# Expert layers: places turned into token numbers by TensorE, rows gathered tile by tile, weights loaded by SyncE

### What is the reference?

```python
# layer 0: 8 experts, one per token (the nearest centroid)
y = down_w[e] @ glu(up_w[e] @ rms_norm(h));  x = x + h + y
# layer 1: 8 experts, the best 2 of each token, and one shared expert for all
y = sum_k share_k * (w2[e_k] @ swiglu(w1[e_k] @ h + b1, w3[e_k] @ h + b3) + b2[e_k])
x = x + y + shared(h)
# layer 3: 6 experts, the best 2 of each token
y = sum_k share_k * (W2[e_k] @ gelu(W1[e_k] @ h + b1[e_k]) + b2[e_k]);  x = x + y
```

### What does the change do?

Rows are no longer scattered. SyncE stores the normalised rows to DRAM in token order in two halves. VectorE builds, for each group of 128 pairs, a 128x128 matrix that marks the column of each pair in its tile, and TensorE multiplies it with the pairs' names (token number and target row), which accumulates a table: for each sorted tile and row the token and the target. GpSimd then gathers rows tile by tile with the tokens, and stores outputs with the targets. SyncE reads the expert of a tile into a register and loads the weights with plain DMAs at that address. In layer 3 the output bias comes with the down weights and is added where the output tile is copied out; the gate product is gone. The filler matmuls ahead of the loops are fewer.

```diff
 # Places
+    def mark_columns(self, dve, columns):
+        N = K * NT
+        dve.wait_ge(self.named, 1)
+        step(nc.vector.tensor_tensor(self.held[:, :, 0:T], bcast(self.core.numbers[:, 0:T], 1, N), bcast(place, 2, T), ALU.is_le))
+        nc.vector.reduce_sum(self.count_held[:], self.held[:, :, 0:T], AX.X)
+        step(nc.vector.tensor_tensor(self.of_tile[:], self.held[:, :, 0:T], self.held[:, :, 1:T + 1], ALU.subtract))
+        for k in range(K):
+            tiles = slice(k * NT, (k + 1) * NT)
+            for m in range(K):
+                nc.vector.tensor_tensor(self.marked[:, tiles, m, :], self.of_tile[:, tiles, :], bcast(self.names[:, k, m, :], 2, T), ALU.mult)
+        step(nc.vector.scalar_tensor_tensor(self.column[:], self.count_held[:], -float(P), place, ALU.mult, ALU.add))
+        for n in range(N):
+            nc.vector.tensor_scalar(columns[:, n, 0:P], self.core.columns, self.column[:, n:n + 1], None, ALU.is_equal).then_inc(self.column_done, 1)
+    def find_tensor(self, pe, columns):
+        for n in range(N):
+            pe.wait_ge(self.column_done, n + 1)
+            done = nc.tensor.matmul(PS[:, 5, 0:self.K * self.T], columns[:, n, 0:P], self.marked[:, n].rearrange("p m i -> p (m i)"), start=(n == 0), stop=(n == N - 1))
+        done.then_inc(self.found, 1)
+    def find_rows(self, dve):
+        dve.wait_ge(self.found, 1)
+        step(nc.vector.tensor_scalar(self.found_row[:], tokens, -1.0, 0.0, ALU.add, ALU.max))
+        nc.vector.tensor_copy(self.token_row[:], self.found_row[:]).then_inc(self.tokens_found, 1)
...
+        nc.vector.tensor_copy(self.target_row[:], self.found_row[:]).then_inc(self.targets_found, 1)
 # SortedExperts
+    def load(self, sp, rows, rows_done):
+        for half in range(2):
+            tiles = slice(4 * half, 4 * half + 4)
+            sp.wait_ge(rows_done, 4 * half + 4)
+            sp.dma_start(self.rows_dram.rearrange("(t p) d -> p t d", p=P)[:, tiles, :], rows[:, tiles, 0:D]).then_inc(self.rows_stored, 16)
+        down_read = self.down_done if self.kind == "glu" else self.out_copied
+        sp.wait_ge(places.done, 1)
+        for i in range(T):
+            j = (S + i) % RING
+            row = self.core.nc.values_load(places.weight_row[0:1, i:i + 1], engines=[mybir.EngineType.SP],
+                                           skip_runtime_bounds_check_because="the number of the expert is clamped to the last one on VectorE")
+            if i >= RING:
+                sp.wait_ge(self.hidden_done, S + i - RING + 1)
+            sp.dma_start(self.slots[j][:, 0:self.up_width], up_dram[bass.ds(row, P), :]).then_inc(self.up_in[j], 16)
+            if i >= RING:
+                sp.wait_ge(down_read, S + i - RING + 1)
+            sp.dma_start(self.slots[j][:, self.up_width:], down_dram[bass.ds(row, P), :]).then_inc(self.down_in[j], 16)
+    def move_rows(self, pool):
+        def gather(i):
+            j = (S + i) % RING
+            if i >= RING:
+                pool.wait_ge(self.flipped, i - RING + 1)
+            nc.gpsimd.indirect_dma_start(self.rows_in[j][:], None, self.rows_dram, at(ap=places.token_row[:, i:i + 1], axis=0)).then_inc(self.rows_loaded[j], 16)
+        def store(i):
+            j = (S + i) % RING
+            pool.wait_ge(self.out_copied, S + i + 1)
+            nc.gpsimd.indirect_dma_start(self.out_dram, at(ap=places.target_row[:, i:i + 1], axis=0), self.out[j][:], None).then_inc(self.stored[j], 16)
+        pool.wait_ge(self.rows_stored, 32)
+        pool.wait_ge(places.tokens_found, 1)
+        for i in range(RING):
+            gather(i)
+        pool.wait_ge(places.targets_found, 1)
+        for i in range(RING, T):
+            gather(i)
+            if i >= RING + 2:
+                store(i - RING - 2)
+        for i in range(T - RING - 2, T):
+            store(i)
 # l0_feed_forward, TensorE
             ex.places.tensor(pe, gate, gate_done)
-            core.keep_busy(7, 54)
-            pe.wait_ge(ex.places.done, 1)
+            core.keep_busy(7, 10)
+            ex.places.find_tensor(pe, ex.gathered)
+            core.keep_busy(7, 8)
             ex.tensor(pe, XT)
 # l1_feed_forward, between the tiles of the shared expert, TensorE and VectorE
+                elif n == 4:
+                    ex.places.find_tensor(pe, ex.gathered)
...
+                elif n == 3:
+                    ex.places.mark_columns(dve, ex.gathered)
+                elif n == 4:
+                    ex.places.find_rows(dve)
 # l3_feed_forward, TensorE and VectorE
             core.keep_busy(0, 15)
-            pe.wait_ge(ex.places.done, 1)
-            bias.tensor(pe, gate, weighed, b2)
-            core.keep_busy(7, 32)
+            ex.places.find_tensor(pe, ex.gathered)
+            core.keep_busy(7, 8)
             ex.tensor(pe, core.HT)
...
-            ex.places.vector(dve, (first, second))
+            ex.places.place_rows(dve, (first, second))
+            ex.places.place_weights(dve)
+            ex.places.mark_columns(dve, ex.gathered)
+            ex.places.find_rows(dve)
             dve.wait_ge(odds_done, 1)
```

More of the change, by code:

```diff
@@ L26 @@
 LAYERS = list(range(12))
-EXPERTS = {2: (8, 3072, 0), 5: (9, 5136, D), 11: (6, 2052, 0)}
+EXPERTS = {2: (8, 3072, 0), 5: (9, 5136, D), 11: (6, 2052, D)}
 SHARED = 5
@@ L46, in __init__ @@
         self.partition = self.consts[:, 2 * P + NT * NT + 24:2 * P + NT * NT + 25]
+        self.columns = self.consts[:, 2 * P + NT * NT + 25:]
         self.eps = self.sb("eps", [P, 3])
@@ L87, in arena, with after_slots @@
         return Arena(self, layer)
+def after_slots(layer):
+    if layer not in EXPERTS:
+        return 0
+    n, width, extra = EXPERTS[layer]
+    return 2 * width + (extra if layer == SHARED else 2 * extra)
 class Arena:
     def __init__(self, core, layer):
-        self.mem, self.at = core.weights[layer % 2], 2 * EXPERTS[layer][1] + EXPERTS[layer][2] if layer in EXPERTS else 0
+        self.mem, self.at = core.weights[layer % 2], after_slots(layer)
     def take(self, *shape):
@@ L113, in load_weights @@
     w, mem = core.dram[f"pack{layer}"], core.weights[layer % 2]
[L114 to L117, removed]
+    at = after_slots(layer)
     sp.dma_start(mem[:, at:at + w.shape[1]], w).then_inc(core.weights_in[layer], 16)
     if layer == SHARED:
+        n, width, extra = EXPERTS[layer]
         for part, columns in (("up", slice(0, width - 4 * D)), ("down", slice(width - 4 * D, width))):
@@ L705, in __init__ @@
         self.places = sb("places", [P, NT, E])
-        self.place, self.place_row = sb("place", [P, choices, NT]), sb("place_row", [P, choices, NT], mybir.dt.uint32)
+        self.place = sb("place", [P, choices, NT])
         self.ended, self.expert = sb("ended", [P, T, E]), sb("expert", [P, T])
         self.weight_row = sb("weight_row", [P, T], mybir.dt.uint32)
-        self.counted, self.placed, self.done = core.sem(f"{name}_counted"), core.sem(f"{name}_placed"), core.sem(f"{name}_weights_placed")
+        self.counted, self.done = core.sem(f"{name}_counted"), core.sem(f"{name}_weights_placed")
+        N = choices * NT
+        self.held, self.count_held, self.column = sb("held", [P, N, T + 1]), sb("count_held", [P, N]), sb("column", [P, N])
+        self.of_tile, self.marked = sb("of_tile", [P, N, T]), sb("marked", [P, N, choices, T])
+        self.names = sb("names", [P, choices, choices, NT])
+        self.laps = (T + RING - 1) // RING
+        self.nobody = sb("nobody", [P, self.laps, RING])
+        self.found_row = sb("found_row", [P, T])
+        self.token_row, self.target_row = sb("token_row", [P, T], mybir.dt.uint32), sb("target_row", [P, T], mybir.dt.uint32)
+        self.named, self.column_done, self.found = core.sem(f"{name}_named"), core.sem(f"{name}_column_done"), core.sem(f"{name}_found")
+        self.tokens_found, self.targets_found = core.sem(f"{name}_tokens_found"), core.sem(f"{name}_targets_found")
     def tensor(self, pe, chosen, chosen_done):
@@ L746, in place_rows @@
             step(nc.vector.reduce_sum(self.place[:, k, :], self.before[:], AX.X))
-        nc.vector.tensor_copy(self.place_row[:], self.place[:]).then_inc(self.placed, 1)
     def place_weights(self, dve):
@@ L757, in place_weights, with name_rows @@
         step(nc.vector.tensor_scalar(self.expert[:], self.expert[:], float(E - 1), float(P), ALU.min, ALU.mult))
-        step(nc.vector.tensor_scalar(self.expert[:], self.expert[:], self.core.partition, None, ALU.add))
         nc.vector.tensor_copy(self.weight_row[:], self.expert[:]).then_inc(self.done, 1)
         dve.wait_ge(self.done, 1)
-    def vector(self, dve, choices):
-        self.place_rows(dve, choices)
-        self.place_weights(dve)
+    def name_rows(self, pool):
+        nc, K, numbers, partition = self.core.nc, self.K, self.core.numbers, self.core.partition
+        pool.wait_ge(self.core.consts_in, 16)
+        nc.gpsimd.memset(self.held[:, :, self.T:], 0.0)
+        for k in range(K):
```

(86 more changed lines are left out.)

36 lines of the change are left out of this document (4 added, 32 removed).

### Where does the old version spend its time?

The page is one execution under the profiler, slowest core; times in us unless marked ns, Lnnn a source line. Parts: engine busy times, 40 slices in busy tenths (PEclk is TensorE's granted clock), DMA queues, the critical chain, the costliest instruction groups (busy, mean ns, idle before and its releaser), DMA issues. The chain is left out here.

```text
span 2120.1 us, 43320 instructions
## 1 busy us (share of the span) xinstructions
PE 1886.2 (89%) x16952; PEld 1459.2 (69%) x16952; DVE 1092.1 (52%) x2733; ACT 800.4 (38%) x2306; POOL 627.4 (30%) x686
## 2 busy tenths in 40 slices
PE   7998879989999899779999979997688899987886
PEld 6887558964677656669999857775444577655675
DVE  6775771154166437845555545556743655274211
ACT  3662250122156424314333325553501666435131
POOL 2321213510044302350233203332202466222463
PEclk9999878999999999989999989998799999997899
DMA  2223035944034110042799541111012355101386
GB/s 105 62 67 46 3 126 193 331 149 149 19 101 101 47 51 2 31 152 115 267 331 328 219 161 47 47 47 41 2 50 71 107 155 156 36 3 51 126 283 216
DMA packets 116400, 243.44 MB, mean 115 GB/s; under 512 B 26720, under 2 KB 75392, under 8 KB 109568
## 3 DMA queue, kind: packets, MB, share of 16 engines
q1 hardware_dynamic: 85696, 117.80, 18.6%
q0 software_dynamic: 21744, 122.16, 15.9%
q10 hardware_dynamic: 8784, 1.05, 0.4%
HBM read 214.69 MB, written 23.13 MB: 112 GB/s over the span
## 5 line engine op out<-in xcount | busy, mean ns | idle before, releaser
L78 PE MATMUL PS<-consts 128*128 128x256 f32 x546 | 134.9, 403 | 28.0 <-PEq L84 12.9
L78 PEld LDWEIGHTS PS<-consts 128*128 128x128 f32 x546 | 108.9, 202 | 49.9 <-issue 23.1
L1956 POOL TENSOR_TENSOR l1x_probs<-l1x_probs,l1x_total 128x512 f32<-128x512 f32 x64 | 65.1, 1038 | 208.8 <-DVE l1x_total L2181 208.8
L1508 PE MATMUL PS<-weights,l0x_ctxT 128*128 128x256 f32 x512 | 120.6, 389 | 3.0 <-ACT l0x_vr L1590 3.0
L998 PE MATMUL PS<-l1f_xT,l1f_slot 128*128 128x128 f32 x1024 | 117.6, 276 | 0.0
L998 PEld LDWEIGHTS PS<-l1f_xT,l1f_slot 128*128 128x128 f32 x1024 | 116.2, 192 | 0.2
L1508 PEld LDWEIGHTS PS<-weights,l0x_ctxT 128*128 128x128 f32 x512 | 95.9, 192 | 17.7 <-issue 4.2
L2681 POOL TENSOR_TENSOR l2x_probs<-l2x_probs,l2x_total 128x512 f32<-128x512 f32 x64 | 65.1, 1039 | 137.8 <-DVE l2x_total L2855 137.8
L226 ACT ACTIVATE std<-moments,eps 128x8 f32<-128x8 f32 x14 | 4.2, 301 | 240.0 <-DVEq L164 130.8
L998 PE MATMUL PS<-HT,weights 128*128 128x128 f32 x512 | 68.4, 294 | 15.2 <-issue 13.5
L998 PEld LDWEIGHTS PS<-HT,weights 128*128 128x128 f32 x512 | 65.6, 207 | 18.6 <-issue 15.9
(11 more groups left out here) (634 smaller groups left out, 4718.6 us busy)
## 6 DMA issues: line engine op xcount, KB each, us to landing
l0x_ctxT<-in_ctxT_dram SPq DMA_DIRECT2D x32, 257.0 KB, 2.6
l1x_ctxT<-in_ctxT_dram SPq DMA_DIRECT2D x32, 257.0 KB
l2x_ctxT<-in_ctxT_dram SPq DMA_DIRECT2D x32, 257.0 KB, 2.6
l3x_ctxT<-in_ctxT_dram SPq DMA_DIRECT2D x32, 257.0 KB
l3x_rows<-ctx_rows_dram SPq DMA_DIRECT2D x32, 257.0 KB
l1x_probsT<-in_ctx_dram SPq DMA_DIRECT2D x32, 256.0 KB, 3.8
l3x_ctx<-in_ctx_dram SPq DMA_DIRECT2D x32, 256.0 KB
weights<-in_pack_dram SPq DMA_DIRECT2D x1, 5252.0 KB, 16.8
```

The costliest lines, as they stand in the source:

```text
L78: self.nc.tensor.matmul(self.PS[:, bank, 0:2 * P], self.ident, self.consts[:, 0:2 * P], start=True, stop=True)
L1508: last = nc.tensor.matmul(PS[:, 2 * (b % 2) + k, half * D:(half + 1) * D], ctxT[b % 2][:, c, half * P:(half + 1) * P], kw[:, c, k * D:(k + ...
L1956: nc.gpsimd.tensor_tensor(p, p, bcast(total[b % 2][:, 2 * n:2 * n + 2], 2, KEYS), ALU.mult).then_inc(probs_done, 1)
```

### How long did it take before?

| what | value |
|---|---|
| time, median of 3 runs | 2121.46 us (2119.56 to 2126.17) |
| profiled execution | 2121.84 us, span 2120.1 us |
| TensorE matmul busy | 1886.2 us (89%) |
| VectorE / ScalarE / GpSimd busy | 1092.1 / 800.4 / 627.4 us |
| HBM traffic over the span | 112 GB/s |
| one indirect DMA of 128 rows: GpSimd busy, and from one start to the next | 0.97 us, 1.27 us |
| the last indirect store, from its issue to its landing | 2.41 us |
| layer 3: first and last product with up weights start | 2005.49 us, 2093.34 us |
| layer 3: last add to X ends | 2116.78 us |

### Did it help?

Run time went down by 2.6%.

The changed kernel takes 2065.55 us (median of 9 runs, 2059.51 to 2074.73) against 2120.8 us before (median of 10, 2115.84 to 2126.61). The ratio is 0.9743, with a 95% interval of 0.9721 to 0.9765: some 55 us less, where 2081 us and a range of 2067 to 2097 were forecast. The profiled execution of the changed kernel took 2066.07 us, with a span of 2064.2 us.

The account below looks back on a forecast made before the run. TensorE was taken to bound the loops of layers 0 and 1, the ring that of layer 3. Gains of 16 (layer 0), 20 and 9 (layer 3), less 5 (layer 1), make 40 us less: 2081 us, range 2067 to 2097.

Parts of the forecast that it names:

- layer 1 gains nothing from the shorter sort: Layer 1, sort: no gain, since the sort was hidden behind the shared expert; with new VectorE work, 5 us lost.
- The new work in layer 1: Layer 1, between two shared tiles: 6 to 7 us of new VectorE work, of which 5 us counted as loss.
- TensorE's search: Accumulating matmuls after the small VectorE operations, ahead of the gather in the expert layers; given no size of their own.
- The heads of layers 0 and 3: Sort to first up product: layer 0 starts near 334.5 us, 16 us earlier; layer 3 near 1985, 20 us earlier.
- the gather: Before the first tile: one gather of rows, 1.0 us plus 2.4 us to land.
- VectorE's marks: Small VectorE operations in place of the scatter: estimated at 3 us for layer 0 and 6 us for layer 3.
- The 16 diagonals: Layer 3, before the first up product: 4.8 us of ScalarE, now standing behind the search.
- The loop of layer 3: Layer 3's 20 turns: with SyncE issuing, 4.0 to 4.1 us a turn instead of 4.5, giving back 9 us.
- The way to the other side: Loops of layers 0 and 1: slower SyncE loads add 2 us per sorted tile, 2157 us; chance of slower 0.04.

### Why was the prediction right in its direction and wrong in its size?

**The main cause of the gain** is that the row of indirect DMAs by GpSimd between sorting and the tiles is gone, 8 in layer 0 and 16 each in layers 1 and 3. Three stretches shrank, and with them 43 of the 56 us: 10.9 us up to the first tile of layer 0 and 15.4 us up to that of layer 3, where the DMAs stood ahead of the first tile, and 17.0 us in layer 1, where they held up the shared tiles of TensorE. With the scatters gone but the weight loads left on GpSimd, the stretch in layer 1 was 16.2 us shorter than before (17.0 with both parts), the one in layer 3 from the choice of the experts to the first tile 16.8 us (17.9), and the head of layer 0 6.3 us (11.0). With the scatters kept and only the weight loads moved to SyncE, these were 7.9, 4.9 and 3.4 us. So in layers 1 and 3 the scatters' going gives nearly all of it; in layer 0 both parts count.

In layer 3 the scatters' issue is not all. In the kernel before, the chain that ended last ran there through the addition of the bias product to X (done at 1982.4 us) and 64 filler matmuls behind it (work without a use), of which the last ones stood 1.4 us apart, like the shared tiles of layer 1:

```profile
1999.40 0.38 PE L78 MATMUL PS<-consts 128*128 128x256 f32 x1 [1.04 <-issue]
2000.79 0.38 PE L78 MATMUL PS<-consts 128*128 128x256 f32 x1 [1.01 <-issue]
2002.19 1.92 PE L78 MATMUL PS<-consts 128*128 128x256 f32 x3 [1.02 <-issue]
2003.91 0.63 PE L978 MATMUL PS<-consts,l3f_rows_in 128*128 128x128 f32 x2
```

The rows of the first three tiles had moved by 2002.5 us, and the line of the first transposes (L978) names no wait; they came straight behind the fillers. What the bias product and the fillers cost there was not tried apart.

**The step that failed: "layer 1 gains nothing from the shorter sort".** The forecast took the 21 us of scatters in layer 1 for hidden, because the shared expert's eight tiles run meanwhile, and counted 5 us of loss for new VectorE work. The stretch from the first shared to the first sorted up product fell instead from 96.1 to 79.1 us. This is the main cause of the miss: 22 us between -5 and +17, more than the 15 us by which the whole forecast was off. While GpSimd issued 22 indirect DMAs in a row, 1.27 us apart, TensorE's instructions began to come in a trickle some 11 us after the first, and kept to it until some 3.5 us after the last. With 16 scatters into a spare tensor added to the changed kernel, the stretch grew from 79.1 to 91.8 us; with a sixteenth of their bytes it was 91.8; with 16 gathers and a pause in their row, 83.5; with plain stores of all the bytes by SyncE, 78.8. The trace of the kernel before had shown it: TensorE took one to four matmuls at a time, with up to 1.8 us between them that only "issue" ended, in a stretch of which the prediction had looked only at GpSimd's side. The hint was a TensorE busy for 72.7 of the 88 us from 924 to 1012 us, beside 100% in the loop right behind. What TensorE waits for in the trickle stays open: the profile names nothing.

**The new work in layer 1 was nearly free of VectorE.** Of the 5 us counted, TensorE's search took 3.7 us and nothing else stood on the path: VectorE's 6 us of marks ran under a tile's matmuls.

**The heads of layers 0 and 3: right, with terms mis-sized.** That scatter, zeroing, reload and bias product leave the path was right. For layer 0 the first up product was forecast at 334.5 us and came at 338.3, with all ahead of it 1.6 us earlier. The mis-sized term is the gather: 1.0 + 2.4 us were counted, from a store on idle engines, but the first rows came 6.1 us after the issue (328.86 to 334.93), while the weights of three tiles, 4.7 MB, filled the DMA engines (0.95 busy from 325 to 338 us); and TensorE transposes the second tile too before its first product. In layer 3 TensorE's search took longer than counted. It took 6.3 us, where the same 32 matmuls took 3.7 us in layer 1 at full clock. It ran at a granted clock of 0.57, near the lower of the two levels (1.2 GHz), after TensorE had idled 2.3 us. Its line in the timeline of the changed kernel:

```profile
1945.45 6.29 PE L814 MATMUL PS<-l3f_sort_marked,l3f_gathered 128*128 128x42 f32 x32 [2.29 <-DVE l3f_gathered L807]
```

and the same stretch, whose last three columns are granted clock, DMA share and GB/s:

```profile
1945.40:1951.70 6.30, 6.25 (x33) 6.25 (x34) 2.93 (x15) 0.00 (x0) 0.00 (x0) 0.57 0.97 344
```

VectorE's marks had ended at 1948.3 us, as forecast, and the search ended 3.4 us later. The 16 diagonals took their 4.8 us behind it, as forecast. In all layer 3 started 15.4 us earlier relative to its own start (20 forecast), and layer 0's head gave 10.9 (16 forecast).

**The loop of layer 3: right, and by two parts that need each other.** Forecast were 4.0 to 4.1 us a turn and 9 us in all; measured 3.9 and 9.6. Some luck is in the 9: the forecast took 4.5 us for a turn before, where the first and last products give 4.4, and with 4.4 its own turns give 6 to 8 us. It also held 350 GB/s for more than the DMA engines would move, since 331 was the most seen. They moved 348 GB/s, 0.98 busy, so they do bound the loop now, but above 331. But the reason given, the issue by SyncE, is half of it. Weight loads by SyncE in the kernel before left the turn at 4.4 us (the rows then wait in the same queue; the whole kernel gained 12 us, ratio 0.9942), and row gathers with the weight loads left on GpSimd, and the stores two tiles earlier, made it 5.8 us (2139.11 us, ratio 1.0123). Of the kernels tried, only the one with both parts gives 3.9.

**The way to the other side** (plain loads slower than indirect ones) did not come: the loops of layers 0 and 1 run at 327 and 321 GB/s, where they ran at 331 and 320.

Sum of the parts: 1.6 us ahead of the first experts, 10.9 and 1.5 in and behind layer 0, 17.0 and 1.8 in layer 1, 15.4 and 9.6 in layer 3, less some 2 us lost in layer 2: 56 us. Beside the forecast this is 22 us more in layer 1 and 10 us less at the heads of layers 0 and 3, so half of the largest error was made good by the next ones, which is luck.

### What carries over to other kernels?

Work of another engine that looks hidden can still slow the one that hides it: before calling it free, look at the busy time of the covering engine in just that stretch, and at lines with idle time that only "issue" ended. Long runs of indirect DMAs issued without a pause are such work; here a pause of 3.3 us in the row cut the loss short (83.5 us, where the row without a pause took 91.8), and plain DMAs by SyncE left it out (78.8). When a resource per turn (here GpSimd's issues, and a queue's order) is near its limit, moves of two transfers can pay only together, so a part tried alone says little on the whole.

### What did the runs show of the hardware that was not expected?

- TensorE's instructions began to come singly 10 to 12 us after GpSimd's first of a row of indirect DMAs in layer 1, in all five kernels that had such a row, and came at full pace again 2 to 4 us after the last or in a pause of 3.3 us. The direction and the bytes did not matter; DMA engines filled by plain transfers did not do it.
- In these traces the onset goes by how much TensorE has done, and not by time. In layer 1 it started 68 to 76 more matmuls, each with a weight load, before the trickle. In layer 3 of the kernel before, where it had less to do, the trickle came after 83 matmuls, 26.6 us after GpSimd's first (1971.8 to 1998.4 us). A row of 14 in layer 0 of that kernel (326.8 to 344.5 us) brought none, with 82 matmuls in it, nor did a row of 16 in layer 3 with the weight loads on SyncE (1962.4 to 1982.5 us), with 52. That fits a stock of instructions that is not filled while GpSimd issues, but no run shows such a stock.
- SyncE was slowed too. Its first six weight loads in layer 1 were issued within 3.4 us in the changed kernel (917.83 to 921.22) and within 6.8 us with the scatters put back (918.57 to 925.38).
- The packets on the queues of kind "instruction" do not show what TensorE lacked. The kernel before, 925 to 961 us:

```profile
q0 software_dynamic: 1287, 7.42, 53.2%
q1 hardware_dynamic: 427, 0.39, 3.2%
q14 instruction: 1, 0.01, 0.1%
```

  and the changed kernel, 911 to 947 us, the same work:

```profile
q1 hardware_dynamic: 864, 8.28, 56.5%
q8 instruction: 3, 0.05, 0.5%
q14 instruction: 2, 0.02, 0.1%
```

  Queue 8 brought three blocks in one and none in the other, but TensorE also started 582 instructions in one (291 matmuls and as many weight loads) and 241 in the other. Blocks on queue 8 start at 902.4, 920.6, 961.4 and 975.2 us in the kernel before, with 255, 294 and 217 TensorE instructions between them, and at 897.9, 916.6, 934.6 and 946.9 us in the changed one, with 266, 294 and 207. So none is late by that count: the one of 920.6 us had landed 13 us before the trickle, and the next came when TensorE had been back at full pace for some 5 us. The Trainium skill, "Runtime: NRT & Kernel Launch", section "Instruction fetch mechanics", says that an engine's instructions come in blocks of 16 KiB through a DMA queue of the sequencer's own; the 0.05 MB of three packets agree. It calls the cost of crossing into a new block "mostly hidden", and no run here speaks against that. That queue 8 is TensorE's is inferred from these counts.
- What GpSimd and the two slowed engines share (the making of descriptors, their queue, or a path in memory), and whether it is instructions at all that are held up, stays open; no run here tells these apart.
